# A 64-row group of TensorE per half of the heads, with the row maxima three halves ahead of exp

### Which function is being tuned?

```python
# layer 1 of the reference: causal; its layer 2 has no mask
scores = jnp.einsum('bhqd,bhkd->bhqk', q, k) / jnp.sqrt(jnp.float32(HD))
scores = jnp.where(causal, -jnp.inf, scores)
attn = jax.nn.softmax(scores, axis=-1)
ctx = jnp.einsum('bhqk,bhkd->bhqd', attn, v)
...
x = _layernorm(x + attention(x))
x = _layernorm(x + ffn(x))          # norm, attention, norm, gate, one expert per token
```

### What was edited?

The operands of a job used a 128-partition tile for each half of the heads, with the rows beyond 51 holding zeros or ones that meet zeros. Now half 0 lies on partitions 0 to 50 and half 1 on partitions 64 to 114 of one tile, and the matmuls take only those 48 or 51 rows. The four tiles that held two halves of two jobs now hold four jobs. The maxima run on the other half of the heads than the exp matmuls they are issued with: in half 0 of job n they are those of half 1 of job n+1, in half 1 those of half 0 of job n+2. Maximum and exp matmuls alternate one by one. The causal mask, one 128-row matmul before, becomes two of 64 rows each, one on all 128 masked columns and one on the last 64. Probability-times-value groups come two at a time, at unit 1 and unit 5. The pipeline ahead of the scores is one job longer, and the load of zeros into the three maximum rows is dropped.

```diff
-LOAD_DMAS = 4
+LOAD_DMAS = 3
+ROWS_G = P // 2
+AHEAD = 4
...
+            def max_half(hf):
+                return 1 + hf, 1 - hf
...
+            def max_matmul(i, par, n, hf, u, a):
+                d, of = max_half(hf)
+                l, r = layer_of(n + d), (n + d) % AHEAD
...
+                at = of * ROWS_G
...
+                    last = nc.tensor.matmul(bank[:, a * nk:(a + 1) * nk], q_ops[at:at + PAIR_ROWS, r, h, blk * P:(blk + 1) * P],
+                                            k_ops[at:at + PAIR_ROWS, r, h, 0:nk], start=(a == 0), stop=(a == n_parts - 1),
+                                            skip_group_check=True)
+                else:
+                    lo = a - nh
+                    cols = bank[:].rearrange("p (a s) -> p a s", a=nh)[:, :, nk - P + lo * ROWS_G:nk]
+                    mask = causal_g[at:at + ROWS_G, 0:P - lo * ROWS_G].unsqueeze(1).to_broadcast([ROWS_G, nh, P - lo * ROWS_G])
+                    last = nc.tensor.matmul(cols, shifted_b[at:at + ROWS_G, (1 - lo) * ROWS_G:(1 - lo) * ROWS_G + P], mask,
+                                            start=False, stop=(a == n_parts - 1), skip_group_check=True)
...
+                at, end = hf * ROWS_G, hf * ROWS_G + M_ROWS
...
+                last = nc.tensor.matmul(bank[:, w * nq:(w + 1) * nq], k_ops[at:end, r, h, kb * P:(kb + 1) * P],
+                                        q_ops[at:end, r, h, q0:S], start=(w == 0), stop=(w == nw - 1),
+                                        skip_group_check=True)
...
-                    if is_job(n + 1) and u < UNITS[layer_of(n + 1)]:
-                        max_unit(i, par, n, hf, u)
+                    if scored:
+                        max_wait(i, par, n, hf, u)
+                    if raised:
+                        exp_wait(i, par, n, hf, u)
+                    for a in range(6):
+                        if scored and a < max_parts(layer_of(k), u):
+                            max_matmul(i, par, n, hf, u, a)
+                        if raised and a < exp_parts(layer_of(n), u):
+                            exp_matmul(i, par, n, hf, u, a)
...
-                        if u == 1:
-                            probs_v(i, par, n, d, late[1], 3)
-                        elif layer_of(late[0]) == 0:
-                            probs_v(i, par, n, d, late[1], 2)
+                    if is_job(late[0]) and u == 1:
+                        for g in (2, 3):
+                            probs_v(i, par, n, late[0] - n, late[1], g)
...
-                        exp_unit(i, par, n, hf, u)
-                        early = {3: 0, 5: 1} if layer_of(n) == 0 else {3: 0, 5: 1, 7: 2}
-                        if u in early:
-                            probs_v(i, par, n, 0, hf, early[u])
+                        if u == 5:
+                            for g in (0, 1):
+                                probs_v(i, par, n, 0, hf, g)
```

More of the change, by code:

```diff
@@ L72, in run_slots @@
 def run_slots(eng, slot):
-    for n in range(-3, 4):
+    for n in range(-AHEAD, 4):
         slot(n // 2, n % 2, n)
-    with eng.Fori(2, 6) as i:
-        for par in range(2):
-            slot(i, par, 4 + par)
+    with eng.Fori(1, 3) as i:
+        for r in range(4):
+            slot(2 * i + r // 2, r % 2, 4 + r)
     for n in range(12, 20):
         slot(n // 2, n % 2, n)
-    with eng.Fori(10, 14) as i:
-        for par in range(2):
-            slot(i, par, 20 + par)
+    with eng.Fori(5, 7) as i:
+        for r in range(4):
+            slot(2 * i + r // 2, r % 2, 20 + r)
     for n in range(28, 34):
@@ L330, in seq_postln_kernel @@
         N_CONSTS = 6 + 2 + 2 + 3 + 2 + 2
-        CONST_STEPS = 19
+        CONST_STEPS = 22
         IDENT_STEPS = 3
@@ L445, in slot @@
                     load_residual(i, par, n)
[L446 to L453, removed]
+                if is_job(n + 3):
+                    store_parts(i, par, n, 3)
+                    load_ops(i, par, n, 3, 0)
+                    load_ops(i, par, n, 3, 1)
                 if is_job(n + 1):
                     load_max(i, par, n, 1, 0)
+                    load_max(i, par, n, 1, 1)
                 if is_job(n - 1) and layer_of(n - 1) == 0:
@@ L463, in _ @@
         def _(pe):
-            def max_unit(i, par, n, hf, u):
-                k, p = n + 1, (par + 1) % 2
-                l = layer_of(k)
-                r = 2 * p + hf
-                done = unit_base(2 * i + par + 1, l) + hf * UNITS[l] + u
-                bank = ps_max[u % 2]
-                if u == 0:
[L472 to L504, removed]
+            def max_half(hf):
+                return 1 + hf, 1 - hf
+            def max_parts(l, u):
+                return 2 if l == 1 else (4 if u < 4 else 6)
+            def max_wait(i, par, n, hf, u):
+                d, of = max_half(hf)
+                k, p = n + d, (par + d) % 2
+                l = layer_of(k)
+                done = unit_base(2 * i + par + d, l) + of * UNITS[l] + u
+                if u == 0:
+                    pe.wait_ge(ops_in[2 * p + of], 16 * LOAD_DMAS * (i + (par + d) // 2 + 1))
+                if not (k == 0 and of == 0 and u < 2):
+                    pe.wait_ge(max_reduced, done - 1)
@@ L505, in exp_unit, with exp_wait, exp_parts, exp_matmul @@
+            def exp_wait(i, par, n, hf, u):
+                l = layer_of(n)
+                done = unit_base(2 * i + par, l) + hf * UNITS[l] + u
+                if u == 0:
+                    pe.wait_ge(m_in[2 * par + hf], 16 * (i + 1))
                 if not (n == 0 and hf == 0 and u < 2):
                     pe.wait_ge(exp_done, done - 1)
+            def exp_parts(l, u):
+                return 2 if l == 1 or u % 3 < 2 else 4
+            def exp_matmul(i, par, n, hf, u, w):
+                l, r = layer_of(n), n % AHEAD
+                nw = exp_parts(l, u)
+                bank = ps_exp[u % 2]
+                at, end = hf * ROWS_G, hf * ROWS_G + M_ROWS
@@ L507, in exp_unit @@
                 if l == 1:
-                    a, kb, w0, nw, q0 = u // 4, u // 2 % 2, 2 * (u % 2), 2, 0
+                    a, kb, w0, q0 = u // 4, u // 2 % 2, 2 * (u % 2), 0
                 elif u % 3 < 2:
-                    a, kb, w0, nw, q0 = u // 3, 0, 2 * (u % 3), 2, 0
+                    a, kb, w0, q0 = u // 3, 0, 2 * (u % 3), 0
                 else:
-                    a, kb, w0, nw, q0 = u // 3, 1, 0, 4, P
+                    a, kb, w0, q0 = u // 3, 1, 0, P
                 nq = S - q0
[L514 to L518, removed]
@@ L555, in turn_max @@
                 if hf == 1:
-                    pe.wait_ge(m_rows_ready, 2 * job + 1)
-                else:
                     pe.wait_ge(v_ready, job + 1)
+                elif n + d >= 1:
+                    pe.wait_ge(m_rows_ready, 2 * job)
                 nc.tensor.matmul(ps_mv[0:TERMS * HH * BLK, 0:P], m_parts[:].rearrange("p t h -> p (t h)"), ident_b[:],
@@ L574, in turn_x @@
             def turn_x(i, par, n):
-                k, p = n + 3, (par + 3) % 2
-                job = 2 * i + par + 3
+                k, p = n + 4, par
+                job = 2 * i + par + 4
                 if layer_of(k) == 0:
-                    pe.wait_ge(xin_in[p], 16 * (i + (par + 3) // 2 + 1))
+                    pe.wait_ge(xin_in[p], 16 * (i + 3))
                     src = xin[:, p]
@@ L586, in turn_x @@
                 if is_job(n - 2) and layer_of(n - 2) == 1:
-                    pe.wait_ge(logits_read, job - 5 - B + 1)
+                    pe.wait_ge(logits_read, job - 6 - B + 1)
                 for blk in range(BLK):
@@ L659, in step @@
             def step(i, par, n, hf):
-                units = max(UNITS[layer_of(k)] for k in (n, n + 1) if is_job(k)) if is_job(n) or is_job(n + 1) else 8
-                for u in range(units):
-                    if is_job(n + 1) and u < UNITS[layer_of(n + 1)]:
-                        max_unit(i, par, n, hf, u)
-                    late = (n, 0) if hf == 1 else (n - 1, 1)
-                    if is_job(late[0]) and u in (0, 1):
-                        d = late[0] - n
-                        if u == 1:
-                            probs_v(i, par, n, d, late[1], 3)
-                        elif layer_of(late[0]) == 0:
-                            probs_v(i, par, n, d, late[1], 2)
-                    if is_job(n) and u < UNITS[layer_of(n)]:
-                        exp_unit(i, par, n, hf, u)
-                        early = {3: 0, 5: 1} if layer_of(n) == 0 else {3: 0, 5: 1, 7: 2}
-                        if u in early:
-                            probs_v(i, par, n, 0, hf, early[u])
-                    if u == 2 and hf == 1 and is_job(n + 3):
-                        turn_x(i, par, n)
-                    if u == MAX_TURN[n < B]:
-                        if hf == 0 and is_job(n):
-                            turn_max(i, par, n, 0, 1)
-                        if hf == 1 and is_job(n + 1):
-                            turn_max(i, par, n, 1, 0)
@@ new lines, in step @@
+                k = n + max_half(hf)[0]
```

(87 more changed lines are left out.)

112 lines of the change are left out of this document (64 added, 48 removed).

### Where does the old version spend its time?

The page is one execution under the profiler, slowest core; times in us unless marked ns, Lnnn a source line. Parts: engine busy times, 40 slices in busy tenths (PEclk is TensorE's granted clock), DMA queues, the critical chain, the costliest instruction groups (busy, mean ns, idle before and its releaser), DMA issues.

```text
span 704.6 us, 20385 instructions
## 1 busy us (share of the span) xinstructions
PE 616.9 (88%) x5816; PEld 395.2 (56%) x5817; DVE 498.5 (71%) x1432; ACT 409.2 (58%) x974; POOL 437.4 (62%) x923
## 2 busy tenths in 40 slices
PE   3599999999999999899999999999999993499992
PEld 1355555655555655555555555555555542499992
DVE  3457776676777777887788878787887845277773
ACT  2055655555556555566666666666666671377772
POOL 7055666556566677735576777777775575177774
PEclk9999999999999999999999999999999996599997
DMA  4565664444444443444344434443333301433320
GB/s 120 104 151 149 169 155 108 102 111 93 93 107 98 96 95 94 93 95 101 86 94 101 102 100 100 100 98 98 97 87 87 68 27 44 139 88 89 88 73 12
DMA packets 76985, 68.89 MB, mean 98 GB/s; under 512 B 10916, under 2 KB 67895, under 8 KB 76928
## 3 DMA queue, kind: packets, MB, share of 16 engines
q1 hardware_dynamic: 68016, 56.55, 34.7%
q0 software_dynamic: 2960, 6.91, 2.7%
q10 hardware_dynamic: 5952, 4.73, 2.3%
HBM read 44.34 MB, written 22.69 MB: 95 GB/s over the span
## 4 chain that ended last, share of the span: by engine, by line
PE 65%; issue 7%; ACT 7%; POOL 6%; DVE 5%; DMA 5%; SPq 2%; ACTq 1%; DVEq 0%; POOLq 0%
PE ps_acc L546 14%; PE ps_exp L516 10%; PE ps_max L479 8%; PE ps_x L597 4%; PE ps_max L740 4%; ACT probs L778 3%; PE ps_acc L752 3%; PE ps_acc L607 3%; DMA qk_ops<-zero_rows 3%; PE ps_mv L570 2%; PE ps_acc L621 2%; PE ps_mv L752 2%; PE ps_max L490 2%; PE ps_exp L740 2%; PE ps_max L492 2%
## 5 line engine op out<-in xcount | busy, mean ns | idle before, releaser
L945 DVE TENSOR_REDUCE negmax<-ps_max 128x2 f32<-128x512 f32 (+1 forms) x448 | 304.5, 686 | 128.6 <-PE ps_max L479 49.4
L778 ACT ACTIVATE probs<-ps_exp 128x512 f32<-128x512 f32 x448 | 263.5, 597 | 161.6 <-PE ps_exp L516 161.2
L516 PE MATMUL ps_exp<-qk_ops 128*128 128x256 bf16 (+1 forms) x1024 | 172.3, 261 | 1.2 <-ACT probs L778 0.6
L479 PE MATMUL ps_max<-qk_ops 128*128 128x256 bf16 x768 | 148.2, 275 | 16.3 <-DMA qk_ops<-zero_rows 8.0
L546 PE MATMUL ps_acc<-probs,v_aug 128*32 128x256 f32 (+1 forms) x2048 | 150.4, 365 | 10.0 <-POOL probs L1299 7.9
L1299 POOL TENSOR_SCALAR_AFFINE_SELECT probs<-probs 128x256 f32<-128x256 f32 (+1 forms) x192 | 91.8, 487 | 83.5 <-ACT probs L778 83.1
L516 PEld LDWEIGHTS ps_exp<-qk_ops 128*128 128x128 bf16 x1024 | 84.0, 98 | 54.5 <-ACT probs L778 18.9
L479 PEld LDWEIGHTS ps_max<-qk_ops 128*128 128x128 bf16 x768 | 65.6, 99 | 50.5 <-DVE negmax L945 18.4
L546 PEld LDWEIGHTS ps_acc<-probs,v_aug 128*32 128x32 f32 x2048 | 40.4, 108 | 62.3 <-issue 41.6
L1479 POOL DMA_INDIRECT out_dram<-zout,tokens x39 | 39.2, 1006 | 19.7 <-issue 10.5
L597 PE MATMUL ps_x<-xT,w_in 128*128 128x256 f32 x128 | 42.9, 422 | 0.9 <-ACT xT L803 0.9
(11 more groups left out here) (145 smaller groups left out, 1032.6 us busy)
## 6 DMA issues: line engine op xcount, KB each, us to landing
parts_dram<-parts SPq DMA_DIRECT2D x32, 384.0 KB, 4.2
qk_ops<-parts_dram SPq DMA_DIRECT2D x64, 192.0 KB
qk_ops<-parts_dram SPq DMA_DIRECT2D x64, 128.0 KB
trow<-rows_dram SPq DMA_DIRECT2D x39, 130.0 KB, 2.1
qk_ops<-parts_dram SPq DMA_DIRECT2D x64, 64.0 KB
xin<-in_L_attn_x_dram SPq DMA_DIRECT2D x16, 128.0 KB, 2.2
xres<-in_L_attn_x_dram SPq DMA_DIRECT2D x16, 128.0 KB, 2.3
w_all<-in_L_ffn_w_dram ACTq DMA_DIRECT2D x8, 256.0 KB, 2.9
```

Of the source, the lines that this page charges most:

```text
L479: last = nc.tensor.matmul(bank[:, a * S:(a + 1) * S], q_ops[:, r, h, blk * P:(blk + 1) * P], k_ops[:, r, h, :], start=(a == 0), stop=(a == ...
L516: last = nc.tensor.matmul(bank[:, w * nq:(w + 1) * nq], k_ops[:, r, h, kb * P:(kb + 1) * P], q_ops[:, r, h, q0:S], start=(w == 0), stop=(w ...
L778: nc.scalar.activation(probs[:, hf, u], ps_exp[u % 2][:], ACT.Exp, scale=SCALE).then_inc(exp_done, 1)
L945: nc.vector.tensor_reduce(dst, src, AX.X, ALU.max, negate=True).then_inc(max_reduced, 1)
```

### How long did it take before?

| | |
|---|---|
| median of 3 | 704.26 us (702.2 to 704.27) |
| span of the profiled execution | 704.6 us |
| busy PE / PEld | 616.9 us (88%) / 395.2 us (56%) |
| busy VectorE / GpSimd / ScalarE | 498.5 us (71%) / 437.4 us (62%) / 409.2 us (58%) |
| chain that ended last: TensorE | 65% |
| of it probabilities times values, exp scores, maximum scores | 14%, 10%, 8% |
| granted TensorE clock, mean | 0.972 |

### What was predicted before the run?

TensorE was taken to bound both attention layers: 82 us saved less 46 us of shape changes, net 36 us; a third given back, 8 us of load waits removed and 4 us of start added made 28 us less, 676 us (648 to 704).

### What happened to the run time?

New time over old: 1.0522, so slower.

The changed kernel took 739.88 us (median of 4 runs, 737.53 to 741.03) against 703.23 us for the kernel before (4 runs): a ratio of 1.0522, 95% interval 1.0496 to 1.0548. It is 36.7 us slower.

The account below looks back on a forecast made before the run.

Parts of the forecast that it names:

- Maximum and exp matmuls on different rows run side by side: Attention layers: exp hidden under the maxima saves 3.4 us a layer 1 job, 1.7 us a layer 0 job, 82 us.
- Each piece of work on all 128 rows between 64-row matmuls costs a change of shape: Attention jobs: leaving the array's shape and returning costs 0.36 us; 1.1 us more a layer 0 job, 1.8 layer 1, 46 us.
- Other engines give back a third of the gain: Attention layers: VectorE's reductions through two banks and waits for maximum and exp banks return a third of the net 36 us.
- whatever leaves TensorE's stream is largely time: Both attention layers: with TensorE busy 92 to 94%, work removed from it shortens the kernel, until VectorE takes over.
- The longer start costs 4 us: Start of the kernel: the longer start costs about 4 us.
- Earlier operands remove 8 us of waiting for loads: Loads of operands: issued earlier, they remove some 8 us of waiting.
- The way to the other side: Attention: row groups do not overlap, shape changes cost 46 us, wider masks 14 us; about 760 us; chance of slower 0.18.
- Fewer trips by pairing the groups: Probability-times-value groups: pairing halves 8 departures from the array's shape a job to 4, each 0.36 us there and back.

### Why was the prediction wrong?

The kernel was forecast at 676 us and took 739.9 us, 36.7 us more than before. The main cause of the loss is TensorE's clock. The change cut TensorE's stream, TensorE then waited for ScalarE, VectorE and loads in pieces of 0.8 to 2.6 us, and behind such waits the granted clock fell from 2.4 to 1.2 GHz, 14 times in the layers, for 6.8 or 13.7 us at a time: 116 us at the lower level, against 3.4 us before. The proof for the layers, which lost 23.6 us, is that work without use makes the kernel faster: with 14 unused matmuls a job at the longest waits, and the maximum rows loaded earlier, the clock stayed full from 61 to 559 us and the kernel took 712.3 us in place of 739.7 us with the earlier rows alone, while the same 14 matmuls in the kernel before cost it 25 us (729.1 us in one run, after 703.9). The start lost another 13.7 us, most of it, by an estimate from two traces, because it too ran at half speed; why it did is not shown.

Point by point:

- *Maximum and exp matmuls on different rows run side by side, worth 82 us of TensorE's stream.* The mechanism was right. Four weight loads of the two row groups start within 0.03 us, and at full clock one unit of two and two matmuls follows the next after 0.23 us, where the four loads of a unit took 0.42 us before: the 0.21 us a unit that were counted, in the main. As time the 82 us can't be read off, since they turned into waits.
- *Each piece of work on all 128 rows between 64-row matmuls costs a change of shape, 46 us more in all.* Right in kind: around a projection of two matmuls an estimate from the rows gives about 0.3 us for such a trip, where 0.36 us had been counted. The sum was not measured by itself. It did not make the kernel slower than before where the clock was full: jobs without a fall took 15 to 16 us in layer 0 (16 to 17 before) and 17.4 to 17.9 us in layer 1 (17.7 to 18.3 before).
- *Other engines give back a third of the gain.* This is the step that failed. It went with the sentence that whatever leaves TensorE's stream is largely time, and both took TensorE's durations at the clock of 1.00 that the windows of the kernel before show. There was no term for the clock: its change was put at nothing without a reason. Waits do not only give back what they last: two waits near the end of layer 1, 1.8 us together, were followed by 6.8 us in which a score matmul took 0.39 to 0.42 us in place of 0.28 us, and two of one row group started 0.19 us apart in place of 0.11 us. Layer 0 lost 9.4 us and layer 1 14.2 us (15 and 13 jobs), where 0.6 and 1.6 us a job of TensorE's stream had been counted as gain. Jobs without a fall show that the waits themselves were mis-sized too: in layer 1 they gained about 0.4 us, a quarter of the 1.6 us and not two thirds, while in layer 0, with the maximum rows loaded earlier, seven jobs of 14.6 to 15.1 us gained about 1.4 us each, more than was counted.
- *The longer start costs 4 us.* It costs 13.7 us: the first exp starts at 51.1 and not at 37.4 us. From 23.5 to 61.6 us two maximum matmuls take 0.60 us, not 0.39. Here TensorE hardly waits: it is busy 19.7 of 20 us, mostly with 48- and 64-row matmuls, and stays at half speed. With 24 unused 128-row matmuls ahead of this stretch and 72 within it the speed rose for good at 37.1 us, at the end of nine of them in a row; they took as long as they saved, so the first exp came no earlier, at 53.95 us. But the same work that took 15.9 us at half speed took about 8.8 us there without the added matmuls. By this estimate some 11 of the 13.7 us are the speed, and what is left to the longer pipeline is under the 4 us that were counted.
- *Earlier operands remove 8 us of waiting for loads.* Wrong: the waits for the zero rows, 8.0 us, went, but ten for the maximum rows, 13.3 us, came. (The wait for the first operands, 11.4 us, ends at 23.5 us and delays nothing: the first score of the kernel before started at 25.0 us.) The ten were due to the order of the DMA queue; with the maximum rows loaded ahead of the later operands they vanished and the kernel took the same 739.7 us, since it waited more for the reductions (34.5 us after 28.4) and the clock fell elsewhere.
- *The way to the other side: no overlap at all, 760 us.* The other side came, by another way; the two row groups did overlap.
- *Fewer trips by pairing the groups.* With the pairing alone, in the kernel before, the kernel took 695.7 us at an unchanged clock, 8 us less, against up to 46 us of trips counted by the rows. It is the one part of the change that was run by itself.

What the lower clock follows is not fully settled. Waits alone do not explain it: in the start the speed stays at half with TensorE busy throughout; the kernel before with paired groups, busy 92% in both layers, keeps its clock; and in layer 1 of the changed kernel two waits of 0.96 and 0.82 us come with a fall in one job and without one in another. Matmuls on part of the rows do not explain it alone either: with the maximum rows loaded earlier the changed kernel had the full clock from 72 to 195 us, with TensorE busy 93%. In that stretch two row groups ran side by side, in the start one alone. The added matmuls use all 128 rows and also close the waits, so which of the two brings the clock back in the layers stays open. The Trainium skill, page "TensorE: Matmul & The Clock Gate", part 1, "The HAM clock gate", says that the gate goes by how busy TensorE has been of late. The falls behind waits agree with it; the start, at half speed with 19.7 of 20 us busy, does not, if busy is read as the profile counts it. There the measurement decides.

### What carries over to other kernels?

When a change takes work from the engine that bounds a kernel, ask what its clock does once it has to wait: read the granted clock by windows, and check it against the duration of one matmul form, since the clock column can say 1.00 where the durations say half. A cheap test of a suspected clock loss is to add unused matmuls just ahead of the waits: if more work makes the kernel faster at a higher clock, and the same work makes the kernel before slower, the clock was the cause. Measure the parts of a change one by one; here the pairing alone gained 1%, and the whole lost 5%.

### What did the runs show of the hardware?

- A stream mostly of matmuls on 48 to 64 of the 128 rows, one row group at a time, ran at half speed for the whole start, 0.60 us for two in place of 0.39 us, with TensorE busy 19.7 of 20 us. The 128-row matmuls of the kernel before, in the same part of the work, were at full speed from 29.7 us on, with TensorE busy 3.4 of the 4 us from 31 us. 24 unused 128-row matmuls in a row ahead of this stream brought the full clock, and a wait of 2.83 us behind them lost it.
- The kernel before lost its clock once in the layers too, at 40 us behind waits of 0.69 and 0.76 us, and had it back by 43.4 us; the changed kernel stayed low for 6.8 or 13.7 us after each fall.
- A wait moved away came back: with the maximum rows loaded earlier, and the 13.3 us of waits for them gone, the half clock in the layers summed to 105.8 us in place of 116 us, at other places.
- Idle time ahead of a fall was short: 0.96 and 0.82 us within 2.6 us in one fall of layer 1.
